# Both chunks' score products of a head issued behind a set's second product, in two column ranges of one PSUM bank

**Trace summary.** How to read it: one execution, slowest core, us unless ns; L and a number is a source line. 1 busy time by engine, 2 the same in 40 slices (tenths; PEclk the granted TensorE clock), 3 DMA queues, 4 the chain that set the end, 5 groups by cost and what they waited for, 6 DMA issues and landing times.

```text
span 2388.7 us, 41739 instructions
## 1 busy us (share of the span) xinstructions
PE 2353.6 (99%) x16478; PEld 1992.8 (83%) x16478; DVE 1442.3 (60%) x2059; ACT 1126.2 (47%) x1921; POOL 736.4 (31%) x801
## 2 busy tenths in 40 slices
PE   8999999999999999999999999999999899999998
PEld 6888888888888887788888888888887788888887
DVE  6556565656555567856565656565656755555558
ACT  5645555555545455645455555555554322222224
POOL 5323332333323232323232333233235521111111
PEclk9999999999999999999999999999999999999999
DMA  4211111111211121311111111111114222121122
GB/s 134 89 44 59 47 47 52 43 56 38 76 47 47 47 73 56 119 46 56 38 56 53 50 47 47 56 39 56 53 52 147 75 75 60 49 62 54 50 71 80
DMA packets 98218, 146.40 MB, mean 61 GB/s; under 512 B 6769, under 2 KB 76273, under 8 KB 97137
## 3 DMA queue, kind: packets, MB, share of 16 engines
q1 hardware_dynamic: 90096, 119.93, 15.5%
q0 software_dynamic: 7936, 23.86, 3.5%
HBM read 135.38 MB, written 8.39 MB: 60 GB/s over the span
## 4 chain that ended last, share of the span: by engine, by line
PE 90%; DVE 4%; issue 2%; ACT 2%; POOL 0%; DMA 0%; DVEq 0%; ACTq 0%; SPq 0%
PE bank L392 27%; PE bank L393 27%; PE bank L394 27%; PE bank L776 5%; PE bank L762 2%; DVE s_lo L1405 1%; PE bank L1018 1%; PE bank L1016 1%; DVE tg L1432 0%; DVE t L1454 0%; ACT go_hi L1106 0%; PE bank L998 0%; PE bank L867 0%; DVE acc L1488 0%; ACT tg L1089 0%
## 5 line engine op out<-in xcount | busy, mean ns | idle before, releaser
L392 PE MATMUL bank<-t_hi,s_hi 128*128 128x512 f32 x1330 | 536.2, 403 | 4.2 <-DVE tg L1432 2.3
L393 PE MATMUL bank<-t_lo,s_hi 128*128 128x512 f32 x1330 | 520.3, 391 | 0.0
L394 PE MATMUL bank<-t_hi,s_lo 128*128 128x512 f32 x1330 | 520.0, 391 | 0.0
L1405 DVE TENSOR_TENSOR s_lo<-raw,s_hi 128x512 fp32r<-128x512 f32 x381 | 324.0, 866 | 101.0 <-ACT s_hi L1056 100.2
L541 POOL TENSOR_TENSOR sq_acc<-sq_acc,sq 128x512 f32<-128x512 f32 x124 | 162.2, 1308 | 589.1 <-ACT sq L1094 589.0
L1074 ACT ACTIVATE snap<-bank 128x512 f32<-128x512 f32 x381 | 225.3, 595 | 195.2 <-PE bank L394 193.0
L1474 DVE TENSOR_TENSOR acc<-acc,bank 128x512 f32<-128x512 f32 x240 | 165.0, 688 | 229.6 <-PE bank L394 229.5
L392 PEld LDWEIGHTS bank<-t_hi,s_hi 128*128 128x128 f32 x1330 | 250.2, 188 | 56.0 <-issue 4.0
L394 PEld LDWEIGHTS bank<-t_hi,s_lo 128*128 128x128 f32 x1330 | 249.9, 188 | 53.3
L393 PEld LDWEIGHTS bank<-t_lo,s_hi 128*128 128x128 f32 x1330 | 250.4, 188 | 46.7 <-issue 0.2
L525 POOL TENSOR_TENSOR raw<-raw 128x256 f32<-128x256 f32 x127 | 97.3, 766 | 596.2 <-DMA raw<-set_w_dram 596.1
(11 more groups left out here) (157 smaller groups left out, 4377.9 us busy)
## 6 DMA issues: line engine op xcount, KB each, us to landing
raw<-set_w_dram SPq DMA_DIRECT2D x127, 512.0 KB, 3.9
raw_o<-out_w_dram SPq DMA_DIRECT2D x32, 512.0 KB, 4.5
fraw<-ffn_w_dram SPq DMA_DIRECT2D x33, 256.0 KB, 2.7
mb<-misc_dram SPq DMA_DIRECT2D x32, 129.0 KB, 4.1
acc<-x_tok_dram SPq DMA_DIRECT2D x4, 1024.0 KB, 5.6
xst<-x_t_dram SPq DMA_DIRECT2D x4, 1024.0 KB, 11.6
out_dram<-res SPq DMA_DIRECT2D x16, 256.0 KB, 2.0
h_spill_dram<-hst SPq DMA_DIRECT2D x4, 512.0 KB, 4.0
```

Of the source, the lines that this page charges most:

```text
L392: pe.matmul(dst, w_h, x_h, start=first, stop=False, skip_group_check=open_bank)
L393: pe.matmul(dst, w_h, x_l, start=False, stop=False, skip_group_check=open_bank)
L394: return pe.matmul(dst, w_l, x_h, start=False, stop=last, skip_group_check=open_bank)
L1405: dve.tensor_tensor(s_lo[:, w % 2, GROUPS[g], :], raw[:, w % 2, GROUPS[g], :], s_hi[:, w % 2, GROUPS[g], :].bitcast(F32), ALU.subtract).th ...
```

**Old kernel.**

- time, median of 3: 2390.72 us
- profiled execution: time, span: 2390.48 us, 2388.7 us
- granted TensorE clock, mean: 0.998 of full speed
- busy: PE / PEld / DVE / ACT / POOL: 99% / 83% / 60% / 47% / 31%
- chain that ended last: PE / DVE / issue: 90% / 4% / 2%
- score matmuls (L762), count and mean: 4096, 199 ns
- value matmuls (L776), count and mean: 1024, 281 ns
- idle of the weight loader before scores, put down to "issue": 45.2 us in 127 places
- idle of DVE before masks (L1440): 145.7 us

**Computes.**

```python
qkv = silu(hidden @ qkv_w.T).reshape(b, s, 32, 3, 128)       # 32 heads, 128 wide
q, k, v = ...                                                # cut into blocks of 32 tokens
def step(kv, blk):
    cq, ck, cv = blk
    scores = einsum('bhnd,bhmd->bhnm', cq, ck) * diag_decay  # inside a block of 32
    intra = einsum('bhnm,bhmd->bhnd', scores, cv)
    inter = einsum('bhnd,bhde->bhne', cq * q_decay, kv)
    kv_next = kv * block_decay + einsum('bhnd,bhne->bhde', ck * k_decay, cv)
    return kv_next, intra + inter
...
xf = xf * rsqrt(mean(xf * xf, -1) + 1e-5)                    # over all heads
attn_out = (sigmoid(hidden @ gate_w.T) * norm_w * xf) @ out_w.T
```

**Change tried.** The scores of chunk 1 are issued directly behind those of chunk 0, after P5, and go to the next 128 columns of the bank; both masks then stand one behind the other in VectorE's order, ahead of `gate_lo` of the head before, and both wait for both scores. `attend` of chunk 0 stays behind P2 and that of chunk 1 behind P4. `both_at_once` returns False for every head, so `o_bank` is always the old bank and the waits for the other bank never apply. The last head of each half (`ends_half`) is done in `tail` with the waits of before.

```diff
+def both_at_once(h):
+    return False
...
+        def ends_half(h):
+            return (h + 1) % HEADS == 0
+        def scores_at(c):
+            return slice(c * P, (c + 1) * P)
+        def o_bank(u):
+            h, c = u // 2, u % 2
+            return bank_x0 if c and both_at_once(h) else bank_o
...
             def score(h, c):
-                wait(pe, masked, u)
+                wait(pe, masked, u if ends_half(h) else 2 * h)
...
-                        mm = pe.matmul(bank_s[b * SEQ:(b + 1) * SEQ, col(t, SEQ)], qk[:, 1, c, at],
+                        mm = pe.matmul(bank_s[b * SEQ:(b + 1) * SEQ, scores_at(c)][:, col(t, SEQ)], qk[:, 1, c, at],
                                        qk[:, 0, c, at], start=True, stop=True)
...
             def after(n, j):
                 if h is not None and j == P5:
                     score(h, 0)
+                    score(h, 1)
...
                 if h is not None and j == P2:
-                    score(h, 1)
                     attend(h, 0)
-                if h is not None and j == P4:
+                if h is not None and j == (P2 if both_at_once(h) else P4):
                     attend(h, 1)
...
             def mask(u):
-                dve.wait_ge(s_done, u + 1)
+                dve.wait_ge(s_done, u + 1 if ends_half(h) else 2 * h + 2)
...
             def one_set(n):            # VectorE
                 added(n, P1)
                 if h is not None:
                     mask(2 * h)
+                    mask(2 * h + 1)
                 if before is not None:
                     gate_lo(2 * before + 1)
...
                 join(n, 0)
-                if h is not None:
-                    mask(2 * h + 1)
                 added(n, P2)
```

More of the change, by code:

```diff
@@ L677, in _ @@
         def _(pe):
+            x0_pieces, x0_values = [0], [0]
             def mix_tile(t):
@@ L770, in attend @@
                 pe.wait_ge(formed, 4 * (h // 4 * 8 + V1) + 4)
-                wait(pe, t1_done, u)
-                wait(pe, sq_done, u)
+                if o_bank(u) is bank_x0:
+                    wait(pe, t1_done, u - 1)
+                    wait(pe, out_acc, x0_pieces[0])
+                    if u < 2:
+                        pe.wait_ge(mix_out, 3 * KH)
+                    x0_values[0] = u + 1
+                else:
+                    wait(pe, t1_done, u)
+                    wait(pe, sq_done, u)
                 if u == UPH:
@@ L775, in attend @@
                 for t in range(TPC):
-                    mm = pe.matmul(bank_o[:, col(t)], vt[:, TPC * c + t, col(h % 4)], sm[:, c, col(t)],
+                    mm = pe.matmul(o_bank(u)[:, col(t)], vt[:, TPC * c + t, col(h % 4)], sm[:, c, col(t)],
                                    start=True, stop=True)
@@ L785, in project_out @@
                 wait(pe, out_acc, g - 1)
+                if bank_out[g % 2] is bank_x0:
+                    wait(pe, t1_done, x0_values[0])
+                    x0_pieces[0] = g + 1
                 if g < 2:
@@ L1093, in square @@
                 wait(act, sq_added, u - 1)
-                act.activation(sq[:, u % 2, :], bank_o[:, :], ACT.Square).then_inc(sq_done, 1)
+                act.activation(sq[:, u % 2, :], o_bank(u)[:, :], ACT.Square).then_inc(sq_done, 1)
             def gate_hi(u):
@@ L1440, in mask @@
                 dve.tensor_tensor(sm[:, c, :].rearrange("p (t b n) -> p t b n", t=TPC, n=SEQ),
-                                  bank_s[:, 0:P].rearrange("p (t n) -> p t n", t=TPC).unsqueeze(2)
+                                  bank_s[:, scores_at(c)].rearrange("p (t n) -> p t n", t=TPC).unsqueeze(2)
                                   .to_broadcast([P, TPC, P // SEQ, SEQ]),
@@ L1454, in gate_value @@
                 dve.scalar_tensor_tensor(out=t1[:, :], in0=tg[:, h // 2 % 2, h % 2, c, :], scalar=1.0,
-                                         in1=bank_o[:, :], op0=ALU.add, op1=ALU.mult).then_inc(t1_done, 1)
+                                         in1=o_bank(u)[:, :], op0=ALU.add, op1=ALU.mult).then_inc(t1_done, 1)
             def gate_lo(u):
```

**Forecast.** TensorE, 99% busy, was taken to bound the kernel: 2390.7 us less 12.4 us for the turn saved plus 1.5 us of VectorE stalls gave 2379.8 us. Predicted 2380 us, range 2376 to 2387, with 0.79 for faster.

**After the run.** About level: a run takes 0.43% less time than it did.

The changed kernel takes 2379.41 us (median of 5 runs, 2377.51 to 2383.43) against 2390.58 us before (median of 5 runs, 2388.75 to 2391.8). The ratio is 0.9957, with a 95% interval of 0.9946 to 0.9967: 11.2 us less. The profiled executions have spans of 2377.0 us and 2388.7 us, at granted clocks of 0.999 and 0.998.

What follows compares the result with a forecast made beforehand.

Steps and rivals of the forecast that it cites:

- TensorE bounds the kernel, and the end moves by the distances between products: Where the change acts, TensorE is 99% busy without gaps, so distances between its products set the end.
- A turn goes away, worth 0.20 us a head, 12.4 us: On TensorE, one switch from large products to small score matmuls goes: 1.62 - 1.03 - 0.39 us in 62 of 64 heads.
- the cost of the second scores behind the first: Behind P5 on TensorE: the 32 second score matmuls were expected to add 0.39 us.
- 1.62 - 1.03 = 0.59 us: Behind P2, scores with values take 1.62 us between products; values alone, behind P4, take 1.03 us.
- 0.09 us of entry: Going into the scores on TensorE costs 0.32 us against 0.23 us of a normal step; this goes.
- 0.12 us by which values behind scores take longer than values alone: Behind P2 on TensorE, values following scores take 0.12 us more than values alone; this goes.
- VectorE's push costs a stall of 0.1 us in 16 sets at G23, 1.5 us: Masks push VectorE's queue back 0.39 and about 0.6 us; mostly absorbed, about 0.1 us stall in 16 G23 sets.
- the low parts of the next weights leave the stretch that they share with GpSimd: On VectorE, two low parts took 1.83 us beside GpSimd against 1.28 us elsewhere; leaving should help absorb the push.
- The way to the other side, more than one set in four stalling 0.7 us: Push reaches VectorE's second join in full: 0.7 us in some 30 sets, 21 us, 2399 us; slower had chance 0.06.

**Why the prediction held, and where its terms missed.**

**The cause.** The gain is one turn of TensorE less for each of 62 heads: one way from the large products into the 32-column score matmuls and out again. In the kernel before, each chunk's scores broke into the stream of large products on their own: the weight loader (the part of TensorE that loads the next matmul's weights) sat idle for 0.35 us before each block, 127 times, 45.2 us in all. Afterwards it was 65 times and 23.1 us. Measured from the start of the last matmul ahead of the small ones to the start of the next large one, the stretch behind the second product (P5) grew by 305 ns and that behind the fourth (P2) shrank by 585 ns, the same in nearly every one of the 62 heads, so 280 ns are saved in each, 17.4 us. With TensorE's order changed and the second mask put back to its old place in VectorE's order, the kernel took 2376.2 us, against 2390.5 us before and 2380.8 us for the change as it is. So the gain is TensorE's, and the mask's new place gains nothing; by the traces it costs about 2 us.

**TensorE bounds the kernel, and the end moves by the distances between products.** Right: it was 99% busy, and the sum of the stretches explains the result within the scatter of single runs (13.1 us from the places, 11.2 us by the medians).

**A turn goes away, worth 0.20 us a head, 12.4 us.** The mechanism was right and the size too small; it is 0.28 us and 17.4 us. The mis-sized term is the cost of the second scores behind the first. It was read as 0.39 us, from the start of the scores to the start of the values behind them. That distance holds the way out of the scores too (126 ns from the last score matmul to the first of the values), and the second scores added only 0.305 us. The other term, 1.62 - 1.03 = 0.59 us taken away behind the fourth product, was measured at 0.585 us.

The forecast also split the turn, into 0.09 us of entry and 0.12 us by which values behind scores take longer than values alone. The first is as said (318 ns against 228 ns), the second is 0.11 us, but it is not a matter of the values. Behind scores the second matmul is late whatever it is: 213 ns in place of 108 ns for values, 335 ns in place of 227 ns for a product. So it is a price of leaving scores. That shows with the second chunk's scores set alone behind the third product, away from the values: the values no longer follow scores, and yet the kernel took 2398.1 us, longer than before. The third part of the 0.28 us, 0.08 us, is the rest of the way out, which the 0.39 us held. The late steps of products were the same before and after (335 ns behind scores, 314 ns behind values), so leaving them out did the sum no harm.

**VectorE's push costs a stall of 0.1 us in 16 sets at G23, 1.5 us.** Right in the place, too small in the sum (16 times 0.1 is 1.6 us, too). The last product (P4) of the G23 sets takes 0.16 us longer in 14 of 16, 2.2 us. The forecast had the low parts of the next weights leave the stretch that they share with GpSimd; they did, 1.28 us in place of 1.83 us. The push of the second mask is the smaller part of this stall: with the mask put back 0.10 us of the 0.16 us stayed. What the forecast missed is the other end of VectorE's queue. In the G01 sets a chain leads from the first join over the gate value to the low part of the weights for V0's first product, and its end stood only 0.05 us ahead of that product's first load before. The change lengthened that stretch by 0.15 us in 14 sets, 2.1 us; with the mask put back it was gone. The two errors of size, 5 us more gain and 3 us more stall, largely cancel, so that the forecast of 2380 us came within 1 us of the 2379.4 us is in part luck.

**The way to the other side, more than one set in four stalling 0.7 us.** The forecast named this as the strongest case against itself, at 2399 us. It didn't come about: the longest regular stall is 0.16 us.

**What the entry is.** With the scores as full 128x128 matmuls, in the same places and behind the same semaphores, TensorE enters them at the normal step of 0.23 us and the idle before them falls from 45.2 us to 0.8 us. In the trace of that kernel the first score weights are loaded during the product matmul ahead of them; with 32 columns load and matmul start together, 0.32 us behind the last product matmul's start. The kernel is 37 us slower all the same (2427.8 us), as full tiles are more work: 1036 ns against 707 ns for a chunk's scores between two products. The Trainium skill, page "TensorE: Matmul & The Clock Gate", section "The mechanism" of "Part 3: Packing small matmuls", says under "What overlaps and what doesn't" that a weight load overlaps running matmuls only where the row group differs; ahead of that it also names a background weight buffer as a way for a load to go ahead. The 32-column loads here agree with it: the first of a block starts together with its matmul. The 128-column ones, loaded 0.22 us ahead of their matmul on the same rows, go against the row-group rule, and the measurement decides; they would fit the buffer, which no run here tests. Why the form makes the difference no run here shows: it may be that the loader cannot work ahead for narrow weights, or that TensorE has to finish its large matmuls before it takes narrow ones.

**What to carry to other kernels.**

Where TensorE is full and small matmuls of another shape stand between its large ones, count the blocks, not only their matmuls: here a block of 32 narrow matmuls (16 in the program, each recorded twice) cost 0.59 us between products, and the same 32 behind others of their kind 0.305 us. Measure the cost of a block up to the second matmul behind it, as that one can be late too. Take the cost of joining two blocks from two blocks of the same shape that already follow each other, not from a neighbour of another shape. What an engine off the bound is made to do earlier has to be followed to the end of its queue: the stall that the forecast missed came at the end of a chain that began with the join behind the moved mask, and it showed at the next set's first product.

**What the runs showed of the hardware.**

Two things had not been expected. Weights 32 columns wide were not loaded ahead of their first matmul (0.35 us of idle in the loader, 127 times), while 128-column ones in the same place were. And the second product matmul behind every block of small matmuls is late too: 335 ns behind scores and 314 ns behind values, where 227 ns is normal.

The traces tie the second to the first. Over all pairs of 512-column matmuls in the kernel before, the step to the next matmul is 335 ns (median) where the first one's weights began to load less than 25 ns ahead of it (70 cases), 314 ns where it was 25 to 50 ns (173 cases), and 227 to 231 ns where it was 200 to 250 ns (some 6400 cases). It needs no small matmuls: behind the stall at P4 of the G23 sets, where the weights waited for VectorE's join, the step is 337 ns as well. That a late load causes the late second step is not shown; no run changed the one without the other.
